# Quantized values turned in bf16, attention projections in fp32r parts, condition weights loaded later, first roots on GpSimd

## What was changed

- ScalarE still quantizes in fp32; VectorE takes the constant off and writes bf16 (`shorten`, eight calls of 512 values a partition), and TensorE turns these with a bf16 identity into PSUM.
- The query, key and output projections are three fp32r products each. ScalarE rounds their weights (`round_qkvo`), GpSimd makes the low parts (`rest_of_qkvo`), and the normalized values and the attention output get high and low parts too. The value projection stays in fp32.
- The roots of the first norm are computed by GpSimd with a power of -0.5, one group at a time; VectorE did both groups in nine steps.
- The condition weights are loaded after the up weights and wait for the second chunk of them; the first chunk is one load in place of two. The later loads are in another order (the output weights, the last feed-forward chunk and the base weights come later).
- The lists of all engines are reordered around this; of those moves only the start of SyncE's list is shown.

```diff
...
+        qkvo, qkvo_lo = place("qkvo", [P, 4, HALVES, D], F32, qkvo_at), place("qkvo_lo", [P, 4, HALVES, D], F32R, qkvo_at)
+        qk_hi, o_hi = place("qk_hi", [P, 2, HALVES, D], F32R, ff_hi_at + 12288), sb("o_hi", [P, HALVES, D], F32R)
+        qkvo_hi = (qk_hi[:, 0], qk_hi[:, 1], None, o_hi[:])
...
-        oT = place("oT", [P, HALVES, GT], F32, up_at + 14336)
+        oT_hi, oT_lo = place("oT_hi", [P, HALVES, GT], F32R, up_at + 14336), place("oT_lo", [P, HALVES, GT], F32R, up_at + 12288)
...
+        h_short = [t[:].rearrange("p a n -> p (a n)").bitcast(BF16).rearrange("p (m n) -> p m n", m=MT) for t in (n_f[0], n_f[1], xn[1], n_f[1])]
...
+                    sp.wait_ge(up_in[1], 16)
...
                 load_x(1)
                 load_up_weights(1)
-                load_condition()
                 load_up_weights(2)
                 load_up_weights(3)
+                load_condition()
...
+                def root_in(g):
+
+                    pool.wait_ge(sq_ready, 2 * (g + 1))
+                    a, y = n_root[:, 2, 2 * g:2 * g + 2], rstd[:, 2 * g:2 * g + 2]
+                    nc.gpsimd.tensor_scalar(a, ms[:, 2 * g:2 * g + 2], 1e-6, None, ALU.add).then_inc(in_root, 1)
+                    pool.wait_ge(in_root, 2 * g + 1)
+                    pool.wait_ge(half_set, 1)
+                    nc.gpsimd.tensor_tensor(y, a, minus_half[:], ALU.pow).then_inc(in_root, 1)
...
-                    act.dma_start(up_raw[:, 0, 0], upT[0][:, 0]).then_inc(up_first_in, 16)
-                    act.dma_start(up_raw[:, 0, 1], upT[0][:, 1]).then_inc(up_in[0], 16)
+                    act.dma_start(up_raw[:, 0], upT[0]).then_inc(up_in[0], 16)
...
+                def round_qkvo(w):
+
+                    act.wait_ge(qkvo_in, 16)
+                    round_weights(qkvo[:, w], qkvo_hi[w], qkvo_hi_ready[w])
...
+                    if c == 0:
+                        act.wait_ge(in_root, 2 * (g + 1))
...
-                    nc.scalar.activation(quant[i][:, span(half, 4)].rearrange("p m t -> p (m t)"), r[half][:], ACT.Copy,
-                                         bias=-ROUND).then_inc(qt_ready, 1)
+                    nc.scalar.activation(quant[i][:, span(half, 4)].rearrange("p m t -> p (m t)"), r[half][:].bitcast(BF16)[:, 0:4 * P],
+                                         ACT.Copy).then_inc(qt_ready, 1)
...
-                def root_in():
-
-                    dve.wait_ge(sq_ready, TILES)
-                    inverse_root(rstd[:, 0:TILES], *(n_root[:, i, 0:TILES] for i in range(3)), ms[:, 0:TILES], 1e-6, newton, 0)
...
+                def short_identity():
+
+                    dve.wait_ge(small_in, 16)
+                    nc.vector.tensor_copy(ident_short[:], ident).then_inc(ident_ready, 1)
+
+                def shorten(g, i, half):
+
+                    n = (2 * g + i) * 2 + half
+                    dve.wait_ge(hs_ready, n + 1)
+                    if n >= 6:
+                        dve.wait_ge(qt_psum, 4)
+                    nc.vector.tensor_scalar(h_short[2 * g + i][:, span(half, 4)].rearrange("p m n -> p (m n)"), h[:, 2 * g + i, span(half, FF // 2)], -ROUND, None, ALU.add).then_inc(short_ready, 1)
...
+                def low_oT(g):
+
+                    dve.wait_ge(oT_ready, g + 1)
+                    nc.vector.tensor_tensor(oT_lo[:].rearrange("p t n -> p (t n)"), r1[:], oT_hi[:].rearrange("p t n -> p (t n)").bitcast(F32),
+                                            ALU.subtract).then_inc(oT_low_ready, 1)
...
-                    pe.wait_ge(hs_ready, n + 1)
+                    pe.wait_ge(short_ready, n + 1)
+                    pe.wait_ge(ident_ready, 1)
                     if n >= 2:
                         pe.wait_ge(qt_ready, n - 1)
                     else:
                         pe.wait_ge((alphas_taken, shifts_taken)[half], TILES)
                     for m in range(4):
-                        mm = nc.tensor.transpose(r[half][:, span(m, P)], h[:, 2 * g + i, span(half * 4 + m, P)], ident)
+                        mm = nc.tensor.transpose(r[half][:].bitcast(BF16)[:, span(m, P)], h_short[2 * g + i][:, half * 4 + m], ident_short[:])
...
-                            mm = nc.tensor.matmul(to[:, span(t, GT)], qkvo[:, which, k, span(t, P)], n_f[g][:, k], start=(k == 0), stop=(k == HALVES - 1))
+                            mm = product(to[:, span(t, GT)], qkvo_hi[which][:, k, span(t, P)], qkvo_lo[:, which, k, span(t, P)],
+                                         n_hi[g][:, k], n_lo[g][:, k], k == 0, k == HALVES - 1)
                     mm.then_inc(proj, 1)
 
                 def project_q(g):
 
-                    pe.wait_ge(nf_ready, nth(NORM_A, g) + 1)
-                    pe.wait_ge(qkvo_in, 16)
+                    pe.wait_ge(lo_ready, GROUPS + g + 1)
+                    pe.wait_ge(qkvo_lo_ready[0], 1)
...
-                    pe.wait_ge(oT_ready, g + 1)
+                    pe.wait_ge(oT_low_ready, g + 1)
+                    if g == 0:
+                        pe.wait_ge(qkvo_lo_ready[3], 1)
                     for i in range(PAIRS):
                         for k in range(HALVES):
-                            mm = nc.tensor.matmul(r0[:, span(i, D)], oT[:, k, span(i, P)], qkvo[:, 3, k], start=(k == 0), stop=(k == HALVES - 1))
+                            mm = product(r0[:, span(i, D)], oT_hi[:, k, span(i, P)], oT_lo[:, k, span(i, P)], o_hi[:, k], qkvo_lo[:, 3, k], k == 0, k == HALVES - 1)
...
```

More of the change, by code:

```diff
@@ L204, in build @@
             by_group("x_in"), *(sem(n) for n in ("small_in", "gw_in", "cw_in", "row_in", "base_in_done")))
-        up_first_in, up_first_hi, up_first_lo, nf_first, hi_first, lo_first = (
-            sem(n) for n in ("up_first_in", "up_first_hi", "up_first_lo", "n_f_first", "n_hi_first", "n_lo_first"))
+        up_first_hi, up_first_lo, nf_first, hi_first, lo_first = (
+            sem(n) for n in ("up_first_hi", "up_first_lo", "n_f_first", "n_hi_first", "n_lo_first"))
         up_in = [sem(f"up_in_{i}") for i in range(UP_CHUNKS)]
@@ L220, in build @@
         out_hi_ready, out_lo_ready = sem("out_hi_ready"), sem("out_lo_ready")
+        qkvo_hi_ready = [sem(f"qkvo_hi_ready_{w}") for w in range(4)]
+        qkvo_lo_ready = [sem(f"qkvo_lo_ready_{w}") for w in range(4)]
+        oT_low_ready = sem("a_oT_low")
+        ident_ready, short_ready = sem("ident_short_ready"), sem("h_short_ready")
         wsum_ready, wmean, wq = sem("wsum_ready"), sem("wmean"), sem("wq")
@@ L379, in _ @@
                 load_gen(12)
+                load_ff(3)
+                flush(4)
                 load_gen(13)
-                flush(4)
+                flush(5)
+                load_gen(14)
+                load_gen(15)
                 load_down()
-                load_gen(14)
-                flush(5)
-                load_gen(15)
                 flush(6)
                 flush(7)
+                load_base()
                 load_up()
@@ L457, in _ @@
                 constants()
+                root_in(0)
+                root_in(1)
                 make_shift()
+                rest_of_qkvo(0)
+                rest_of_qkvo(1)
                 clear_values(0)
+                rest_of_ff(2)
                 clear_values(1)
+                rest_of_qkvo(3)
+                rest_of_ff(1)
                 rest_of_ff(0)
[L462 to L465, removed]
                 rest_of_out(0)
@@ L468, in _ @@
                 rest_of_out(1)
+                rest_of_ff(3)
                 add_offset(1)
+                make_base()
             @block.scalar
@@ L691, in _ @@
                 load_first_weights()
+                norm_high_first(0)
                 round_up_first(0)
+                square_in(0)
+                round_up_first(1)
                 norm_high_first(1)
                 take_x(0)
-                norm_high_first(0)
-                round_up_first(1)
-                square_in(0)
+                norm_high(NORM_0,1)
                 round_up(1)
+                gelu(0,0,0)
+                round_up(2)
+                round_up(3)
+                gelu(0,0,1)
+                gelu(0,1,0)
                 square_in(1)
-                gelu(0,0,0)
-                gelu(0,0,1)
-                round_up(2)
+                gelu(0,1,1)
+                take_x(1)
+                gelu(0,2,0)
                 take_alphas()
[L704 to L708, removed]
                 take_shift()
                 gelu(0,2,1)
+                round_vectors()
+                gelu(0,3,0)
+                gelu(0,3,1)
                 weight_size()
-                gelu(0,3,0)
-                round_vectors()
-                gelu(0,3,1)
+                gelu(1,0,0)
                 take_alphas_by_token(0)
-                gelu(1,0,0)
+                take_alphas_by_token(1)
                 gelu(1,0,1)
                 gelu(1,1,0)
-                take_x(1)
-                take_alphas_by_token(1)
                 quantize(0,0)
-                take_alphas_by_token(2)
+                quantize(0,1)
```

(119 more changed lines are left out.)

162 lines of the change are left out of this document (81 added, 81 removed).

## What the kernel has to compute

```python
# block 0: gated MLP whose hidden values are quantized per token, weights to -1, 0, 1
scale = cond @ norm_w.T + 1.0
h = x * (scale[:, None, :] * rsqrt(mean(x * x) + 1e-6))
val, gate = split(h @ up_w.T, 2)                 # 1024 each
h = val * gelu(gate)
s = 127.0 / clip(max(abs(h), axis=-1), 1e-5)
hq = clip(round(h * s), -128, 127) / s
x = hq @ weight_quant(down_w).T + x
# block 1: attention with 16 heads of 16 features, then SwiGLU
n = gamma_a * rmsnorm(x) + beta_a
q, k, v = split(n @ W_q.T), split(n @ W_k.T), split(n @ W_v.T)
x = x + alpha_a * ((softmax(0.25 * q k^T) @ v) @ W_o.T)
n = gamma_f * rmsnorm(x) + beta_f
x = x + alpha_f * ((silu(n @ gate_w.T) * (n @ hidden_w.T)) @ out_w.T + out_b)
# block 2: adapter whose weights are generated from the condition
Wd_b = Wd + 0.1 * (cond @ Wdd.T + bdd);  Wu_b = Wu + 0.1 * (cond @ Wdu.T + bdu)
x = x + relu(x @ Wd_b.T + bd) @ Wu_b.T + bu
# block 3: layer norm plus a tanh of the condition
out = (layernorm(x) * weight + bias + tanh(cond @ lin_w.T + lin_b)) * weight + bias
```

## Where the time went without the edit

| what | value |
|---|---|
| device time, median of 3 runs | 152.49 us (151.01 to 153.13) |
| the profiled execution: its own time, span of the slowest core | 151.14 us, 149.4 us |
| spans of the 8 cores | 144.9 to 149.4 us |
| PE (TensorE matmul) busy | 135.8 us, 91% |
| DVE (VectorE) busy | 92.4 us, 62% |
| ACT (ScalarE) busy | 81.9 us, 55% |
| POOL (GpSimd) busy | 27.8 us, 19% |
| chain that ended last, by engine | PE 59%, DVE 19%, DMA 9%, ACT 5%, issue 4% |

### Profiler output for the unedited kernel

The page is one execution under the profiler, slowest core; times in us unless marked ns, Lnnn a source line. Parts: engine busy times, 40 slices in busy tenths (PEclk is TensorE's granted clock), DMA queues, the critical chain, the costliest instruction groups (busy, mean ns, idle before and its releaser), DMA issues.

```text
span 149.4 us, 3356 instructions; the slowest of 8 cores (144.9 to 149.4 us)
## 1 busy us (share of the span) xinstructions
PE 135.8 (91%) x1304; PEld 106.9 (72%) x1304; DVE 92.4 (62%) x232; ACT 81.9 (55%) x167; POOL 27.8 (19%) x28
## 2 busy tenths in 40 slices
PE   7817988999999899999999989999999999999960
PEld 7807866877776467766876657797797799969930
DVE  1006668999999654490018457566674477678983
ACT  3015658746987798937494368654544234520620
POOL 3000001400007900002609202990030000000000
PEclk9996899999999999999999999999999999999999
DMA  4799999998245609899996699999940048500021
GB/s 58 200 243 198 300 420 316 332 329 328 82 154 165 248 2 294 267 311 369 353 336 257 226 375 259 303 314 325 375 84 10 0 70 184 97 4 0 0 73 70
DMA packets 11073, 31.11 MB, mean 208 GB/s; under 512 B 1202, under 2 KB 5938, under 8 KB 8626
## 3 DMA queue, kind: packets, MB, share of 16 engines
q1 hardware_dynamic: 10626, 30.28, 64.7%
q10 hardware_dynamic: 432, 0.62, 2.4%
HBM read 28.27 MB, written 2.62 MB: 207 GB/s over the span
## 4 chain that ended last, share of the span: by engine, by line
PE 59%; DVE 19%; DMA 9%; ACT 5%; issue 4%; SPq 1%; DVEq 0%; ACTq 0%
DMA up_raw<-in_upT 9%; PE gen_bank L1456 9%; PE score L1331 8%; PE score L1332 8%; PE score L1333 8%; PE r L1489 5%; DVE h L993 3%; DVE part_max L1001 3%; PE r L1581 3%; PE r L1514 3%; PE r L1598 2%; PE score L1557 2%; DVE up_lo L852 2%; PE r L1667 2%; PE score L1551 2%
## 5 line engine op out<-in xcount | busy, mean ns | idle before, releaser
L1331 PE MATMUL score<-n_hi,ff_hi 128*128 128x256 f32 x64 | 18.8, 294 | 0.0
L1332 PE MATMUL score<-n_lo,ff_hi 128*128 128x256 f32 x64 | 18.0, 280 | 0.0
L1333 PE MATMUL score<-n_hi,ff_lo 128*128 128x256 f32 x64 | 17.9, 280 | 0.0
L1456 PE MATMUL gen_bank<-gin,gen_cond 128*32 128x512 f32 x128 | 17.0, 604 | 0.7 <-ACT gout L605 0.6
L1331 PEld LDWEIGHTS score<-n_hi,ff_hi 128*128 128x128 f32 x64 | 12.0, 188 | 2.6 <-issue 2.5
L1331 PE MATMUL score<-up_hi,n_hi 128*128 128x512 f32 x30 | 12.4, 413 | 1.4 <-DVE h L993 0.7
L605 ACT ACTIVATE gout<-gen_bank 128x512 f32<-128x512 f32 x16 | 9.5, 594 | 6.2 <-PE gen_bank L1456 6.1
L1096 DVE TENSOR_TENSOR f_lo<-f_h,f_hi 128x256 fp32r<-128x256 f32 x16 | 9.1, 582 | 5.6 <-ACT f_hi L665 5.6
L657 ACT ACTIVATE gel<-score 128x256 f32<-128x256 f32 x16 | 6.1, 383 | 11.1 <-PE score L1333 11.0
L408 POOL TENSOR_TENSOR ff_lo<-ff_raw,ff_hi 128x1024 fp32r<-128x1024 f32 x4 | 9.4, 2368 | 14.6 <-ACT ff_hi L475 14.5
L1332 PEld LDWEIGHTS score<-n_lo,ff_hi 128*128 128x128 f32 x64 | 12.0, 188 | 0.0
(11 more groups left out here) (198 smaller groups left out, 317.0 us busy)
## 6 DMA issues: line engine op xcount, KB each, us to landing
gin<-in_genW SPq DMA_DIRECT2D x16, 1024.0 KB, 7.8
ff_raw<-in_ffT SPq DMA_DIRECT2D x4, 512.0 KB, 17.9
generated<-gout SPq DMA_DIRECT2D x32, 64.0 KB, 7.0
up_raw<-in_upT SPq DMA_DIRECT2D x3, 512.0 KB, 13.6
down_raw<-in_downT SPq DMA_DIRECT2D x1, 1024.0 KB, 16.4
out_raw<-in_outT SPq DMA_DIRECT2D x1, 1024.0 KB, 21.4
qkvo<-in_qkvoT SPq DMA_DIRECT2D x1, 1024.0 KB, 24.0
wd<-generated SPq DMA_DIRECT2D x2, 512.0 KB, 8.8
```

The lines of the kernel that those rows point to most:

```text
L1331: nc.tensor.matmul(out_, w_hi, a_hi, start=start, stop=False, skip_group_check=quiet)
L1332: nc.tensor.matmul(out_, w_hi, a_lo, start=False, stop=False, skip_group_check=quiet)
L1333: return nc.tensor.matmul(out_, w_lo, a_hi, start=False, stop=stop, skip_group_check=quiet)
L1456: mm = nc.tensor.matmul(gen_bank[32 * i:32 * i + 32, :], gen_cond[:], gin[t % GEN_RING][:, span(i, BANK)], start=True, stop=True, tile_pos ...
```

## On the chip

Slower: a run takes 3.2% more time than it did.

The changed kernel took 156.37 us (median of 5 runs, 155.35 to 167.18); the kernel before, on the same chip, 152.49 us (5 runs, 150.22 to 153.13). The ratio is 1.032 [1.025, 1.039]: slower, where 149.0 us was forecast. The ratio is formed from fast runs alone, so two of the five runs of the change are not in it: that of 167.18 us, in which one die had a granted clock of 0.81 to 0.83 on its slowest cores, and one of 156.37 us.

What follows compares the result with a forecast made beforehand. TensorE was taken to bound the kernel once the first weights landed, with VectorE feeding it. TensorE savings of 3.4 us plus 1 us at the start, less 1 us for added work, gave 3.4 us off: 149.0 us, between 145.8 and 151.8.

Steps and rivals of the forecast that it cites:

- Work taken off TensorE is worth its own length as long as VectorE does not fall behind.: From the first weights' landing on, TensorE sets the time, fed by VectorE; each us taken off it was to save a us.
- the sum: TensorE savings of 3.4 us, a start some 1 us better, and 1 us of cost for added work: net 3.4 us off.
- bf16 turns of the quantized values, 1.5 us: Turning quantized values on TensorE: about 0.06 us each in bf16 for 0.109 in fp32, saving 1.5 us over 32 turns.
- Projections in fp32r, 1.9 us in all: Query and key projections on TensorE were to save 1.3 us over both groups, the two output projections 0.6 us.
- A start 1 us better: At the start, roots of one group on GpSimd and up weights not sharing queues with condition weights: 1 us or so saved.
- Conversions and splits, a cost of 1 us: Eight VectorE conversions of some 0.3 us, 2.4 us in all, and a rounding and subtraction before each projection: 1 us allowed.
- the 3.4 us: The net gain forecast for the whole kernel, after the cost of the added work.
- The strongest way to the other side: VectorE's conversions delay the gated values and each attention projection waits about 1 us for its low part, four times: 153.5 us.

## Afterwards

### Why the prediction missed

The main cause of the slowdown is none of the work that the change adds. TensorE waited for its own code, which comes by DMA in blocks of 256 instructions. An fp32 product of the projections was four records of TensorE (two weight loads, two matmuls), and in fp32r it is six. With these 33 additional records ahead of it, nearly all of the densest stretch of tiny matmuls, where the attention applies its weights to the values and computes the next scores, lay in one block, which ran through in 3.9 us instead of 6.2. At two of the crossings from block to block TensorE then stood still on six of eight cores, because the next code came late beside the 1 MB loads of generator weights: 3.55 us a core in place of 0.58, up to 3.20 us at one boundary. On two cores the granted clock fell to 1.2 GHz for 3.4 us behind the second stop, and a generator tile took 1.92 us instead of 1.00.

Three runs show it. The change with 144 useless instructions in the idle time at the start (the padded change from here on), which moves the boundaries, had stops of 0.67 us and ended 3.7 us earlier a core in the profiled execution; 0.6 us of it was won at the start, by a higher clock. Over all runs its cores took a mean of 147.2 us in place of 149.9, and the kernel before 147.0. The change without the generator loads kept the short block and had no stop over 0.04 us. The change with fp32 projections, with more matmul work, had stops of 0.15 us and took 152.75 us in place of 156.37. A short block alone is not enough: the kernel before with 32 useless instructions had one of 3.5 to 3.9 us, and a single core of eight stopped for long, where the code came late.

Point by point:

- **"Work taken off TensorE is worth its own length as long as VectorE does not fall behind."** This is the step that failed. It names two engines that can set the time, and the instruction supply set it too. VectorE was not full in the stretch from 24 to 32 us (busy for 6.89 of 8 us). The turns and projections took about 2.9 us off TensorE (1.05 and 1.9), and TensorE stood 5 us longer. Two terms of the sum failed beside it, as told below: the start and the cost of the added work. By the account at the end they alone turn the gain into a loss of 0.8 us, and the stops add 3.0 us.
- **bf16 turns of the quantized values, 1.5 us.** The mechanism was right, the size nearly: 0.61 us for eight, 0.076 us each in place of 0.06, so 1.05 us by pace. Putting the fp32 turns back in the padded change made the stretch that holds them 1.0 us longer, where the clock was the same.
- **Projections in fp32r, 1.9 us in all.** The pace of 0.12 us per matmul held, and so did the sum. The 24 matmuls of queries and keys of one group took 2.83 us where 2.8 was predicted and 3.46 had been; the 12 of one output projection took 1.42 us where 1.4 was predicted and 1.73 had been. What reached the time is less: with these projections back in fp32 the kernel took 1.5 us more outside the stops (0.95 us before the turned scores, 0.6 us behind them). Their price in instructions was not in the sum at all: 6 records for each product of 4.
- **A start 1 us better.** It came 1 us worse. GpSimd's roots gave what they should: the first gelu came at 16.9 us instead of 18.6. But with the condition weights later and the first chunk as one load, the first gain matmuls ran at 9.5 us instead of 8.4, the first hidden matmul at 13.1 us instead of 11.7, and the clock was at 1.2 GHz for 4.3 us in place of 0.85. The 65th matmul with the up weights began at 33.1 us instead of 32.1, and at 32.5 us in the padded change, where the clock was low for 1.3 us. There, putting the old first loads back won 1.0 us for the first hidden matmul and nothing for the turned scores.
- **Conversions and splits, a cost of 1 us.** A conversion takes 0.42 us and not 0.3, 3.4 us in all. The cost was felt from 42 to 56 us, where TensorE now waits:

```profile
PE r L1536 <- DVE xn L1082: 1.3, 1, 1.3
PE turn L1470 <- DVE xn L983: 1.0, 1, 1.0
PE r L1536 <- ACT vec L610: 0.8, 1, 0.8
```

These are the longest waits of TensorE from 38 to 60 us on the slowest core (us in all, times, longest us): for a conversion, for the scaling behind the root, and for ScalarE's alphas. From the first turn to the first scores TensorE is idle for a mean of 2.7 us where it was 0.6. With the turns in fp32 and no conversions 1.9 us of it stayed, so most comes with the new order of the lists, which had no term in the sum. From the 65th matmul with the up weights to the turned scores the change took 0.3 us more than before, though it saves 1.0 us by its turns and 0.95 us by its projections there. By that (an estimate) the rest of the change costs 2.2 us in this stretch, where 1 us was allowed for the whole kernel. That is why, even without the stops, nothing of the 3.4 us is left: padded, the change ends at a mean of 146.95 us against 146.43.

- **The strongest way to the other side** named VectorE and a wait of 1 us for each of four low parts, and 153.5 us. TensorE waited for one low part, that of the first attention output, and for 0.4 us, as the waits of the padded change from 60 to 100 us show:

```profile
PE r L1397 <- DVE oT_lo L1121: 0.4, 1, 0.4
```

So the added work eats the gain, and the 3 us on top are the stops.

The account closes on the profiled executions. The start is 1.0 us later and the stretch up to the turned scores 0.3 us longer. Behind them the stops add 3.0 us and the half clock about 0.4 us (an estimate: 3.4 us at half the clock on two of eight cores), and the faster projections take 0.5 us off (79.70 us in the run without generator loads against 80.21 before, the stops of both taken out). That makes 4.2 us, and 4.2 was measured. Over all runs the difference is 2.9 us, and no other execution was profiled; since the padded change takes 2.7 us of it away, the stops were probably shorter there, but no trace shows it.

### What to carry to other kernels

Count the instructions of an engine, not only their durations: TensorE ran through 256 of them in 3.9 us here, while loads of 1 MB were queued, and then stood for its code, and an edit far ahead of that stretch decided where the boundaries fell. Before a slower result is put down to the new work, look for "issue" inside a run of like matmuls, number the records, and see whether the stops are 256 apart. A few idle instructions in a stretch that waits anyway move the boundaries; here they cost nothing, and they make two versions comparable. They are no cure: the kernel before, with 32 of them, had a stop of 3.50 us on one core and no more than 0.4 us on the others. And compare means over all runs: the one profiled execution of the change was over a microsecond longer than its other ones.

### What the runs showed of the hardware

- Without the generator loads, the packet with TensorE's next code started 0.4 us after two of the boundaries and 1.0 us after the third. With them it started 1.1 to 5.7 us after, by the means of the kernels, and from 0.2 up to 7.8 us on single cores.
- A stopped TensorE goes on 1.2 to 1.6 us after the packet has landed (50 stops). The packet itself takes 0.9 to 1.4 us in nine cases of ten, and up to 2.5 us.
- The packet can come late even where the DMA engines have an idle stretch. This view of core 6 of the change from 82 to 89 us (busy tenths in 40 slices) has no traffic between 82.5 and 85.0 us. TensorE crossed the boundary at 82.1 us, and the packet started at 89.61 us, behind the next load:

```profile
DMA  1010000000000000049900019999295995959957
```

What holds it back there is open; no run separated it. The Trainium skill, page "DMA: Bandwidth & Descriptors", section "Queues, rings and completion order", says that each DMA engine takes turns among its queues packet by packet. By that a block of code that is asked for at the boundary would wait for little more than a packet of another queue. The 7.5 us of this core don't agree with that, unless it was asked for later; the trace doesn't show when.
- The pace of a bf16 turn (128 x 128) is 0.076 us, that of an fp32 one 0.109 us. A power and an addition on GpSimd take 0.83 us each for 128 x 2 values.
